# Attention on one core: ScalarE copies the products for the softmax maxima as bf16, VectorE takes maxima of halves

## The chip, the cores and the metric

One core of one Trainium2 chip runs the whole program in one launch. The metric is the device time of the execution in microseconds, median of the runs. A core has TensorE (matrix products, results into PSUM), VectorE, ScalarE and GpSimd (elementwise work), and SyncE, which here issues transfers. Each engine runs its own queue in order; semaphores tie the queues.

## The reference, cut

```python
x = x + attn_a(layernorm(x))     # x: 32 batches x 256 positions x 128; 16 heads of 8
x = x + ffn(layernorm(x))        # 8 experts, the two best per row
x = x + attn_b(layernorm(x))     # a gated recurrence along the positions
x = x + ffn(layernorm(x))
# inside attn_a, for a batch:
scores = einsum('bhqd,bhkd->bhqk', q, k) / sqrt(8) + mask   # causal, a learned bias per head and distance
attn = softmax(scores)
o = einsum('bhqk,bhkd->bhqd', attn, v)
x = x + o @ out_w.T + out_b
x = x + relu(layernorm(x) @ w1.T + b1) @ w2.T + b2
```

## The kernel before

The change lies in `attention`, the first stage, a pipeline over the 32 batches written out by hand: each engine has a `body(b)` that calls short functions in a fixed order, on different batches at a time, and `b` counts up. What a function is called for (`b + 1`, `b - 2`) says how far ahead or behind its batch is. Nothing schedules at build time or run time but these orders and the semaphores.

In `body(b)` TensorE goes through eight rounds, `fill(b, n, j, ...)`, one per pair of heads j. A round makes two things. In `score_banks` come the scores of pair j of batch b, transposed, keys by queries, 2 x 384 columns (the causal part alone), from which the exponentials are taken. In `max_banks` come scores of another pair for a later batch, queries by keys, whose only use is the maximum over the keys. That one gets its biases by six bf16 products with the identity (`bias_for_max`) ahead of the products of q and k. Both banks have one buffer: the next round can't write `max_banks` before its reader has raised `maxed_free`, nor `score_banks` before `scores_free`.

VectorE takes the maxima of each round in `reduce_max` from PSUM, three per head, merges two of them in `merge_max`, and TensorE transposes them (`max_T`). ScalarE writes the negated maxima, rounded, as `maxhi`, VectorE the rest as `maxlo` (both `take_max`), and SyncE's queue spreads the two into rows of the operand `qs` (`spread_max`), so that the products for the scores subtract the maximum.

The biases of the scores go in two ways. For the pairs in `ON_PE`, 3 and 6, TensorE adds them in the bank (`bias_of_scores`, two f32 products per head) and ScalarE takes the exponentials from PSUM. For the other pairs VectorE's `add_mask` adds them and leaves the sum in `ebuf`, from which `exponentials` reads. Four groups of heads are then weighed with the values (`weigh`), turned (`turn`), divided by their sums (`normalise` on VectorE), turned again and projected (`out_T`, `out_proj`). The MLP of batch b - 2 runs in between (`mlp_T`, `mlp_up_1`, `mlp_up_0`, `mlp_down`), as do the projections of batches ahead (`norm_T`, `project_q`, `project_kv`, with ScalarE's `take_values`, `take_upper_k` and others), and the router of batch b - 4.

All these small results share two banks of PSUM, bankT and bankW. Each is used in a fixed turn, here for bankT:

```python
T_USES = {"xmT": 2, "ot": 1, "up": 2, "row": 4, "oT": 1, "max": -1, "project": -3}
```

`takeT("up", c)` makes TensorE wait until all uses ahead of it in this turn have been freed: `mlp_up_1` (the use "up") writes bankT only after `normalise` has freed "ot", which `turn` wrote, and `project_q` ("project") only after "max" is freed.

Of the kernel before, what the change touches and what calls it, by code (L numbers as in the profile page):

```python
# [9 lines left out]
F32 = mybir.dt.float32  # L10
# [9 lines left out]
P = 128  # L20
# [276 lines left out]
def attention(nc, ctx, s, ins, xres, ident, identb, w, z, region, share, slots_dram, pads_dram):  # L297
# [8 lines left out]
    ON_PE = (3, 6)  # L306
# [291 lines left out]
    maxlo = sb("maxlo", [H, 2 * P], F32R)  # L598
# [8 lines left out]
    mx = sb("mx", [P, RING, H, 3])  # L607
    mq = sb("mq", [P, H])
# [34 lines left out]
    hi_ready, lo_ready, maxhi_ready, max_ready = sem("hi_ready"), sem("lo_ready"), sem("maxhi_ready"), sem("max_ready")  # L643
# [48 lines left out]
    def some(n):  # L692
        return n > 0
# [21 lines left out]
    with nc.Block() as block:  # L715

        @block.tensor
        def _(pe):
# [97 lines left out]
            def fill(c, n, j, c_max, n_max, j_max):  # L816
# [6 lines left out]
                if exists(c) and j == 0:  # L823
                    pe.wait_ge(max_spread, 32 * (c + 1))
# [141 lines left out]
            def body(b, n):  # L966
                after, before = (n + 1) % RING, (n - 1) % RING
                fill(b, n, 0, b + 1, after, 3)
                mlp_down(b - 3, 1)
                mlp_T(b - 2)  # L970
                fill(b, n, 1, b + 1, after, 4)
                project_kv(b + 2)
                weigh(b - 1, before, 3)
# [12 lines left out]
                max_T(b + 1, after)  # L986
# [3 lines left out]
                weigh(b, n, 1)  # L990
# [11 lines left out]
        def _(dve):  # L1002
            ch = Chain(dve, vchain)

# [39 lines left out]
            def reduce_max(c, n, j):  # L1044
                if not exists(c):
                    return
                dve.wait_ge(maxed_full, 8 * c + j + 1)
                places = 4 * (2 * j % 4) + j // 2
                nc.vector.reduce_max(mx[:, n, places:places + 5:4, :],  # L1049
                                     max_banks[:, :, 0:BK].rearrange("p h (k c) -> p h k c", k=3), AXX).then_inc(maxed_free, 1)  # L1050

            def merge_max(c, n):
                if not exists(c):
                    return

                if some(c):
                    dve.wait_ge(maxhi_ready, c)
                dve.wait_ge(maxed_free, 8 * c + 8)
                nc.vector.tensor_tensor(mq[:], mx[:, n, :, 0], mx[:, n, :, 1], ALU.max).then_inc(max_ready, 1)

            def take_max(c):
                if not exists(c):
                    return
                dve.wait_ge(maxhi_ready, c + 1)
                nc.vector.scalar_tensor_tensor(maxlo[:], bankTW[0:H, 0, 0:2 * P], -1.0, maxhi[:].bitcast(F32),
                                               ALU.mult, ALU.subtract).then_inc(T_free, 1)
# [134 lines left out]
            def body(b, n):  # L1201
                after, before = (n + 1) % RING, (n - 1) % RING
                reduce_max(b + 1, after, 3)
                add_mask(b, 0)
                finish(b - 3)
                take_low_xm(b - 2)
                sort(b - 5)
                reduce_max(b + 1, after, 4)
                add_mask(b, 1)
                norm_stats(b + 3)  # L1210
                take_k(b + 2)
                add_mask(b, 2)
                reduce_max(b + 1, after, 5)
                normalise(b - 1)
                reduce_max(b + 1, after, 6)
                add_mask(b, 3)
                norm_moments(b + 3, n)
                number(b - 5)
                row_stats(b - 3)
                pick(b - 5)  # L1220
                reduce_max(b + 1, after, 7)
                add_mask(b, 4)
                merge_max(b + 1, after)
                members(b - 5)
                row_moments(b - 3)
                add_mask(b, 5)
                reduce_max(b + 2, before, 0)
                place_a(b - 5)
                take_max(b + 1)
                reduce_max(b + 2, before, 1)  # L1230
                add_mask(b, 6)
                second_norm(b - 1, before)
                second_moments(b - 1)
                place_b(b - 5)
                reduce_max(b + 2, before, 2)
                add_mask(b, 7)
                place_c(b - 5)
                take_q(b + 3)
# [17 lines left out]
        def _(act):  # L1256
# [28 lines left out]

            def take_max(c):
# [4 lines left out]
                if some(c):  # L1291
                    act.wait_ge(max_spread, 32 * c)
                nc.scalar.activation(maxhi[:], bankTW[0:H, 0, 0:2 * P], ACT.Copy, scale=-1.0).then_inc(maxhi_ready, 1)
# [76 lines left out]
            def body(b):  # L1370
                exponentials(b - 1, 7)
                take_xmT(b - 2)
                exponentials(b, 0)
                take_values(b + 2)
                take_upper_k(b + 2)
                take_O(b - 1, 1)
                exponentials(b, 1)
                exponentials(b, 2)
                exponentials(b, 3)
                take_up_1(b - 2)  # L1380
                take_up_0(b - 2)
                take_rowT(b - 4)
                take_logits(b - 4)
                exponentials(b, 4)
                take_oT(b - 1)
                take_norm(b + 3)
                take_max(b + 1)
                exponentials(b, 5)
                exponentials(b, 6)
                take_O(b, 0)  # L1390
                take_upper_q(b + 3)

# [10 lines left out]
        def _(sp):  # L1403
# [20 lines left out]
            def spread_max(c, n):  # L1424
                if not exists(c):
                    return
                sp.wait_ge(maxhi_ready, c + 1)
                sp.dma_start(qs[n][SLOTS - 1:P:LANE, :, :].bitcast(F32), maxhi[:].bitcast(F32)).then_inc(max_spread, 16)
                sp.wait_ge(T_free, useT("max", c) + 1)
                sp.dma_start(qs[n][SLOTS - 1 + LANE // 2:P:LANE, :, :].bitcast(F32), maxlo[:].bitcast(F32)).then_inc(max_spread, 16)  # L1430
# [916 lines left out]
```

## Time and profile before

| | us |
|---|---|
| median of 3 runs | 1530.31 |
| lowest, highest | 1524.97, 1536.55 |
| the profiled execution | 1531.72 |
| its span, first to last instruction | 1530.0 |

In the profile PE is TensorE, PEld its weight loads, DVE VectorE, ACT ScalarE, POOL GpSimd, SP SyncE; L and a number is a line of the kernel. A line of a view by stretches gives the length, the busy us and count of instructions of PE, PEld, DVE, ACT and POOL, the granted clock of TensorE as a share of full speed, the busy share of the transfer engines and GB/s. In a timeline a row is one instruction or several alike, merged, by its start and length; brackets show idle time of the engine ahead of it and what ended that. Products of TensorE overlap: how long a step takes is read from the start of one to the start of the next. An attention stage of 32 bodies takes the time from some 100 to 740 us of the span; experts, recurrence and experts again follow.

### The profile page before, as it was taken

To read this page: it belongs to the slowest core of one execution; us is meant where nothing else is said; L and a number is where in the kernel's file an instruction comes from. 1 tells how busy PE (TensorE), PEld (TensorE's weight loads), DVE (VectorE), ACT (ScalarE), POOL (GpSimd) and SP (SyncE) were. 2 spreads that over 40 slices of the span, in tenths; PEclk is the share of its full clock that TensorE was granted. 3 is DMA by queue.
4 is the path that set the end of the run, shared out by engine and by line. 5 is a ranking of instruction groups with operands and counts; after the bars stand their busy time and mean duration, and the time that the engine had idled before them with its cause. 6 is when DMAs were issued, how large, how long until landed. Compare 5 with 4: busy or idle time off the path is not lost. (4 is left out here: it accounts for less than half of the span.)

```text
span 1530.0 us, 38053 instructions
## 1 busy us (share of the span) xinstructions
PE 1224.5 (80%) x11973; PEld 1020.1 (67%) x11973; DVE 1185.5 (77%) x3798; ACT 797.7 (52%) x1748; POOL 971.0 (63%) x1152
## 2 busy tenths in 40 slices
PE   3688999999999999999853999947676752999950
PEld 2456777777777777777643999945554642999950
DVE  6367888888888889888646888857888864888858
ACT  2135555555555555555513666636666642666630
POOL 4214557777777777776674777753887883777750
PEclk9569999999999999999976999979999875999985
DMA  8120111111111111111043333321222212333338
GB/s 218 48 70 31 46 40 56 59 46 55 55 59 50 55 52 56 61 45 52 17 136 88 102 108 107 107 72 49 76 83 73 76 40 84 97 107 107 107 112 275
DMA packets 101456, 121.47 MB, mean 79 GB/s; under 512 B 18072, under 2 KB 81360, under 8 KB 101008
## 3 DMA queue, kind: packets, MB, share of 16 engines
q1 hardware_dynamic: 70240, 76.38, 16.8%
q0 software_dynamic: 17280, 35.95, 6.9%
q10 hardware_dynamic: 13744, 6.75, 1.6%
q8 instruction: 100, 1.64, 0.4%
q14 instruction: 92, 0.75, 0.2%
HBM read 49.45 MB, written 44.46 MB: 61 GB/s over the span
## 5 line engine op out<-in xcount | busy, mean ns | idle before, releaser
L1049 DVE TENSOR_REDUCE mx<-max_banks 128x6 f32<-128x768 f32 x256 | 244.3, 954 | 79.4 <-PE max_banks L796 78.1
L1306 ACT ACTIVATE region<-ebuf 128x768 f32<-128x768 f32 x192 | 162.4, 846 | 87.7 <-DVE ebuf L1078 86.3
L1078 DVE TENSOR_TENSOR ebuf<-score_banks,region 128x768 f32<-128x768 f32 x192 | 182.4, 950 | 12.8 <-PE score_banks L808 11.3
L1712 POOL DMA_INDIRECT choice_rows<-second_yo,second_xg x142 | 137.2, 966 | 58.8 <-issue 42.1
L1712 POOL DMA_INDIRECT choice_rows<-first_yo,first_xg x142 | 137.0, 965 | 58.8 <-issue 42.1
L1581 POOL DMA_INDIRECT expert_rows<-d_rows,a_d_index x128 | 135.0, 1055 | 33.1 <-issue 19.1
L2128 POOL DMA_INDIRECT expert_rows<-d_rows,z_d_index x128 | 131.5, 1028 | 37.4 <-issue 32.1
L1470 POOL TENSOR_TENSOR rs<-arg,neghalf 128x4 f32<-128x4 f32 x32 | 33.2, 1037 | 176.0 <-DVE arg L1026 176.0
L773 PE MATMUL max_banks<-identb,region 128*128 128x128 bf16 x512 | 104.6, 228 | 13.6 <-DVE mx L1049 13.6
L799 PE MATMUL max_banks<-region_r 32*128 32x256 f32 x512 | 102.0, 393 | 16.2 <-DVE ebuf L1078 10.5
L851 PE MATMUL bankO<-region,vaug 128*32 128x256 f32 (+1 forms) x2048 | 111.6, 336 | 0.0
L775 PE MATMUL max_banks<-identb,region 128*128 128x128 bf16 x512 | 103.6, 226 | 0.0
L777 PE MATMUL max_banks<-identb,region 128*128 128x128 bf16 x512 | 103.6, 226 | 0.0
L812 PE MATMUL score_banks<-region_r 32*128 32x256 f32 x512 | 99.9, 387 | 2.7 <-ACT region L1303 1.9
L1303 ACT ACTIVATE region<-score_banks 128x768 f32<-128x768 f32 x64 | 52.0, 812 | 94.6 <-PE bankO L851 63.7
L1788 ACT ACTIVATE first_silu<-first_bgu,first_biases 128x256 f32<-128x256 f32 x142 | 67.5, 475 | 51.8 <-issue 31.0
L1788 ACT ACTIVATE second_silu<-second_bgu,second_biases 128x256 f32<-128x256 f32 x142 | 67.5, 475 | 51.0 <-issue 29.5
L1824 DVE SCALAR_TENSOR_TENSOR first_hT<-first_bgu,first_biases,first_silu 128x256 f32<-128x256 f32 x142 | 68.2, 483 | 26.9 <-ACT first_silu L1788 20.4
L1824 DVE SCALAR_TENSOR_TENSOR second_hT<-second_bgu,second_biases,second_silu 128x256 f32<-128x256 f32 x142 | 68.1, 483 | 26.6 <-ACT second_silu L1788 19.9
L1739 PE MATMUL first_bgu<-first_xhi,first_whi 128*128 128x256 f32 x284 | 86.9, 306 | 0.0
L1739 PE MATMUL second_bgu<-second_xhi,second_whi 128*128 128x256 f32 x284 | 86.6, 305 | 0.0
L799 PEld LDWEIGHTS max_banks<-region_r 32*128 32x128 f32 x512 | 50.0, 189 | 48.3 <-DVE ebuf L1078 14.2
(341 smaller groups left out, 4399.4 us busy)
## 6 DMA issues: line engine op xcount, KB each, us to landing
region_r<-region_r SPq DMA_DIRECT2D x192, 128.0 KB
first_xg<-expert_rows SPq DMA_DIRECT2D x71, 132.0 KB
second_xg<-expert_rows SPq DMA_DIRECT2D x71, 132.0 KB
z_rows<-choice_rows SPq DMA_DIRECT2D x32, 256.0 KB
c_rows<-choice_rows SPq DMA_DIRECT2D x16, 512.0 KB
out<-xres ACTq DMA_DIRECT2D x16, 256.0 KB
choice_rows<-first_yo,first_xg POOLq DMA_INDIRECT x142
choice_rows<-second_yo,second_xg POOLq DMA_INDIRECT x142
```

The costliest lines, as they stand in the source:

```text
L773: nc.tensor.matmul(max_banks[:, hh, 0:P], biasb[:, h, P:2 * P], identb[:], start=True, stop=False, skip_group_check=True)
L799: last = nc.tensor.matmul(max_banks[:, hh, 0:2 * P], qs[n][rows(h), h // 4, P:2 * P], ks[n][rows(h), h // 4, :], start=False, stop=True, s ...
L851: last = nc.tensor.matmul(bankO[VW * i:VW * (i + 1), g // 2, out:lo + 2 * P], vaug[:, n, kt, h, :], p32[:, (h // 2) % 4, h % 2, cols], sta ...
L1049: nc.vector.reduce_max(mx[:, n, places:places + 5:4, :], max_banks[:, :, 0:BK].rearrange("p h (k c) -> p h k c", k=3), AXX).then_inc(maxed ...
L1078: nc.vector.tensor_tensor(ebuf[:, half_of_ebuf(c, j), :, :], score_banks[:, :, 0:BK], bias32[:, plain(j), :], ALU.add).then_inc(scores_fre ...
L1306: nc.scalar.activation(p32[:, j % 4, :, :], ebuf[:, half_of_ebuf(c, j), :, :], ACT.Exp).then_inc(exped, 1)
L1581: pool.indirect_dma_start(slots_dram, bass.IndirectOffsetOnAxis(ap=d.index[:, m % 2, k, t:t + 1], axis=0), d.rows[:, (2 * m + t // 2) % DE ...
L1712: pool.indirect_dma_start(choice_dram, bass.IndirectOffsetOnAxis(ap=xg[:, i % G, t, E:E + 1].bitcast(I32), axis=0), yo[:, i % 4, t, :], No ...
L1739: nc.tensor.matmul(dst, wh[:, at], xhi[:, i % 2, :], start=True, stop=False)
L1788: nc.scalar.activation(act_[:, f, :], bgu[i % 2 * NF + f][:, 0:2 * P], ACT.Silu, bias=biases[:, i % 4, f:f + 1]).then_inc(silu_done, 1)
L1824: nc.vector.scalar_tensor_tensor(hT[:, i % 4, f, :], bgu[i % 2 * NF + f][:, 2 * P:4 * P], biases[:, i % 4, NF + f:NF + f + 1], act_[:, f, ...
L2128: pool.indirect_dma_start(slots_dram, bass.IndirectOffsetOnAxis(ap=d.index[:, m % 2, k, t:t + 1], axis=0), d.rows[:, (2 * m + t // 2) % DE ...
```

## The change

`ON_PE` is empty: every pair's biases are added by `add_mask`, and TensorE makes no `bias_of_scores`. `reduce_max` from PSUM is gone. ScalarE's new `copy_for_max` copies a round's products from `max_banks` to `copied` in SBUF as bf16 and frees the bank. VectorE then takes maxima of halves in SBUF: `fold_keys` (the two blocks of keys of the later queries), `fold_half` (128 to 64), both in three groups of pairs (`FOLDS`), `fold_on` (64 to 32 to 16) for all heads at once, and a `reduce_max` of 16 for the 32 sets. The maxima are bf16, so one part holds them: `maxlo` and its transfer are gone, ScalarE's `take_max` frees bankT, and `max_T` is two bf16 products with the identity. The orders of all three bodies are new.

```diff
-    ON_PE = (3, 6)
+    ON_PE = ()
...
+    mx = sb("mx", [P, 2, H], BF16)
+    copied = sb("copied", [P, H, BK], BF16)
+    fold = sb("fold", [P, H, 2, P // 2], BF16)
+    FOLDS = ((0, 3), (3, 6), (6, 8))
...
-                nc.tensor.transpose(bankTW[0:H, 0, 0:P], mx[:, n, :, 2], ident[:])
-                nc.tensor.transpose(bankTW[0:H, 0, P:2 * P], mq[:], ident[:]).then_inc(T_full, 1)
+                nc.tensor.matmul(bankTW[0:H, 0, 0:P], mx[:, 1, :], identb[:], start=True, stop=True)
+                nc.tensor.matmul(bankTW[0:H, 0, P:2 * P], mx[:, 0, :], identb[:], start=True, stop=True).then_inc(T_full, 1)
...
+            def fold_keys(c, g):
+                first, past = FOLDS[g]
+                dve.wait_ge(maxed_free, 8 * c + past)
+                at = slice(2 * first, 2 * past)
+                marks[g] = ch.mark(nc.vector.tensor_tensor(copied[:, at, P:2 * P], copied[:, at, 0:P], copied[:, at, P:2 * P], ALU.max))
...
+            def fold_half(c, g):
+                halves = copied[:, at, P:BK].rearrange("p h (q c) -> p h q c", q=2)
+                ch.wait(marks[g])
+                nc.vector.tensor_tensor(fold[:, at, :, :], halves[:, :, :, 0:P // 2], halves[:, :, :, P // 2:P],
+                                        ALU.max).then_inc(folded, 1)
...
+            def fold_on(c, width):
+                if width == P // 4:
+                    dve.wait_ge(folded, len(FOLDS) * (c + 1))
+                else:
+                    ch.wait(marks[P // 2])
+                two = fold[:].rearrange("p h q c -> p (h q) c")
+                marks[2 * width] = ch.mark(nc.vector.tensor_tensor(two[:, :, 0:width], two[:, :, 0:width], two[:, :, width:2 * width],
+                                                                   ALU.max))
...
+            def reduce_max(c, width):
+                ch.wait(marks[2 * width])
+                nc.vector.reduce_max(mx[:].rearrange("p q (g a) -> p a g q", g=4),
+                                     fold[:].rearrange("p (a g) q c -> p a g q c", g=4)[:, :, :, :, 0:width], AXX).then_inc(max_ready, 1)
...
+            def copy_for_max(c, j):
+                act.wait_ge(maxed_full, 8 * c + j + 1)
+                g = sum(j >= past for first, past in FOLDS)
+                if some(c) and j == FOLDS[g][0]:
+                    act.wait_ge(folded, len(FOLDS) * (c - 1) + g + 1)
+                nc.scalar.copy(copied[:, 2 * j:2 * j + 2, :], max_banks[:, :, 0:BK]).then_inc(maxed_free, 1)
...
-                nc.scalar.activation(maxhi[:], bankTW[0:H, 0, 0:2 * P], ACT.Copy, scale=-1.0).then_inc(maxhi_ready, 1)
+                nc.scalar.activation(maxhi[:], bankTW[0:H, 0, 0:2 * P], ACT.Copy, scale=-1.0).then_inc(T_free, 1)
```

The orders, at the three places that the prediction speaks of. On VectorE, the middle of a body, before: `take_k`, the addition of pair 2, a reduction, `normalise` (RECIPROCAL and `onrm`), a reduction and the start of `norm_moments`.

```order
L1041 SCALAR_TENSOR_TENSOR region_r<-bankTW,bqk,region_r 128x256
L1078 TENSOR_TENSOR ebuf<-score_banks,region 128x768
L1049 TENSOR_REDUCE mx<-max_banks 128x2x3
L1087 RECIPROCAL rden<-bankTW 128x32
L1089 TENSOR_TENSOR onrm<-bankTW,rden 128x128 x2
L1049 TENSOR_REDUCE mx<-max_banks 128x2x3
L1020 BN_AGGR mv<-stats 128x2 x2
```

Now, from `take_k` on: the additions of pairs 2 and 3 (`ebuf`), with `norm_moments` and `row_stats` between, and `normalise` behind them.

```order
L1043 SCALAR_TENSOR_TENSOR region_r<-bankTW,bqk,region_r 128x256
L1096 TENSOR_TENSOR ebuf<-score_banks,region 128x768
L1022 BN_AGGR mv<-stats 128x2 x2
L1027 TENSOR_SCALAR arg<-mv 128x2
L1028 TENSOR_SCALAR arg<-mv 128x2
L1158 BN_STATS stats<-xres 128x6 x2
L1096 TENSOR_TENSOR ebuf<-score_banks,region 128x768
L1105 RECIPROCAL rden<-bankTW 128x32
L1107 TENSOR_TENSOR onrm<-bankTW,rden 128x128 x2
```

`normalise` stood two instructions behind the addition of pair 2 and ahead of anything of round 3; now it is behind the addition of pair 3, which needs round 3. On ScalarE, from `take_values` (`vaug`) to the end of the MLP's results (`hT`), `take_rowT` (`dT`) and what follows it, before:

```order
L1279 COPY vaug<-bankTW 128x32x8
L1284 ACTIVATE region_r<-bankTW,bqk 128x256
L1315 COPY outT<-bankO 128x512
L1306 ACTIVATE region<-ebuf 128x768 x2
L1303 ACTIVATE region<-score_banks 128x768
L1341 ACTIVATE hT<-bankTW,b 128x256 x2
L1332 ACTIVATE hT<-bankTW,b 128x256 x2
L1358 COPY dT<-bankTW 128x256
L1367 COPY a_d_logits<-bankTW 128x16
```

Now, with `copied` the copies for the maxima and `region<-ebuf` the exponentials of pairs 1 to 3:

```order
L1296 COPY vaug<-bankTW 128x32x8
L1301 ACTIVATE region_r<-bankTW,bqk 128x256
L1333 ACTIVATE region<-ebuf 128x768
L1311 CAST copied<-max_banks 128x768
L1333 ACTIVATE region<-ebuf 128x768
L1311 CAST copied<-max_banks 128x768
L1368 ACTIVATE hT<-bankTW,b 128x256 x2
L1359 ACTIVATE hT<-bankTW,b 128x256 x2
L1333 ACTIVATE region<-ebuf 128x768
L1385 COPY dT<-bankTW 128x256
L1311 CAST copied<-max_banks 128x768
```

The copies that free `max_banks` for rounds 3, 4 and 5 stand behind exponentials and the MLP's results. On TensorE, around the transposes of the maxima, before: `out_T`, `norm_T`, `max_T` (`mx`, `mq`), `rank`, then round 6, and behind it `out_proj`, a `weigh` and `project_q`.

```order
L879 MATMUL bankTW<-ident,onrm 128x128 x2
L735 MATMUL bankTW<-ident,xn 128x128 x2
L762 MATMUL bankTW<-ident,mx 16x128
L763 MATMUL bankTW<-ident,mq 16x128
L212 MATMUL bankTW<-a_d_member,beforeb 128x32
```

Now, behind round 6: `out_proj`, `max_T`, `project_q` and the first bias product of round 7.

```order
L889 MATMUL bankTW<-wo,oT 128x128 x2
L763 MATMUL bankTW<-identb,mx 16x128
L764 MATMUL bankTW<-identb,mx 16x128
L745 MATMUL bankTW<-xnT,wqkv 128x256
L774 MATMUL max_banks<-identb,region 128x128
```

`max_T` moved from ahead of round 6 to directly ahead of `project_q`, which uses the same bank.

## Rows read from the trace of the kernel before

**Rows 1.** The stretch 400 to 500 us: busy us of five engines, clock, DMA

```profile
400.00:500.00 100.00, 94.42 (x1158) 73.24 (x1150) 88.73 (x233) 56.07 (x106) 71.00 (x95) 1.00 0.17 57
```

**Rows 2.** One line, `merge_max`, 200 to 700 us: ns min/median/max, first and last start

```profile
L1059 DVE TENSOR_TENSOR mq<-mx x24: 167/170/176, 202.0 to 696.0; 128x16 f32<-128x16 f32 x24
```

**Rows 3.** The timeline of TensorE in one body: start us, us, line, out<-in

```profile
410.02 0.66 PE L864 MATMUL bankTW<-ident,outT 128*128 128x128 f32 x4 [0.58 <-ACT outT L1315]
...
410.99 0.45 PE L787 MATMUL score_banks<-biashi,identr 128*128 128x384 f32 x1
...
411.86 0.23 PE L773 MATMUL max_banks<-identb,region 128*128 128x128 bf16 x1
...
412.30 0.38 PE L799 MATMUL max_banks<-region_r 32*128 32x256 f32 x2
...
412.68 0.39 PE L919 MATMUL bankTW<-xmhi,region_r 128*128 128x256 f32 x1
...
414.19 0.23 PE L773 MATMUL max_banks<-identb,region 128*128 128x128 bf16 x1
...
415.01 0.44 PE L945 MATMUL bankTW<-ident,d_rows 128*128 128x128 f32 x2
...
416.64 0.22 PE L773 MATMUL max_banks<-identb,region 128*128 128x128 bf16 x1
...
418.45 0.27 PE L762 MATMUL bankTW<-ident,mx 128*16 128x128 f32 x1 [0.33 <-ACT oT L1349]
```

**Rows 4.** VectorE's groups, 100 to 700 us: xcount | busy us, mean ns | idle before

```profile
L1049 DVE TENSOR_REDUCE mx<-max_banks 128x6 f32<-128x768 f32 x224 | 213.7, 954 | 51.8 <-PE max_banks L796 50.6
L1078 DVE TENSOR_TENSOR ebuf<-score_banks,region 128x768 f32<-128x768 f32 x168 | 159.6, 950 | 5.7 <-PE score_banks L808 4.3
...
L1065 DVE SCALAR_TENSOR_TENSOR maxlo<-bankTW,maxhi 16x256 fp32r<-16x256 f32 x28 | 11.3, 403 | 0.0
```

**Rows 5.** ScalarE's groups, 100 to 700 us, the same columns

```profile
L1306 ACT ACTIVATE region<-ebuf 128x768 f32<-128x768 f32 x168 | 142.2, 846 | 69.4 <-DVE ebuf L1078 68.1
L1303 ACT ACTIVATE region<-score_banks 128x768 f32<-128x768 f32 x55 | 44.7, 812 | 79.2 <-PE bankO L851 52.9 <-PE score_banks L808 26.3
```

**Rows 6.** VectorE's groups, 740 to 1530 us, the same columns

```profile
L1813 DVE CAST first_wlo<-region_r 128x512 fp32r x71 | 30.4, 427 | 0.2 <-issue 0.2
...
L2052 DVE TENSOR_TENSOR z_val<-z_gate,z_relu 128x256 f32<-128x256 f32 x32 | 13.6, 425 | 1.1
...
L1657 DVE TENSOR_TENSOR region_r<-region,region_r 128x512 fp32r<-128x512 f32 x8 | 5.7, 714 | 0.3
...
L278 DVE TENSOR_REDUCE first_t_ex<-first_t_ge 1x72 f32<-1x576 f32 x1 | 0.7, 741 | 0.0
```

**Rows 7.** ScalarE's groups, 0 to 100 us, the same columns

```profile
L443 ACT CAST region<-region 128x512 bf16<-128x512 f32 x6 | 3.7, 616 | 14.5 <-DVE region L502 14.5
```

**Rows 8.** The timeline of VectorE in the body of rows 3

```profile
411.72 0.35 DVE L1087 RECIPROCAL rden<-bankTW 128x32 f32<-128x32 f32 x1
412.10 0.49 DVE L1089 TENSOR_TENSOR onrm<-bankTW,rden 128x128 f32<-128x128 f32 x2
```

**Rows 9.** The timeline of ScalarE in that body

```profile
408.74 0.37 ACT L1279 COPY vaug<-bankTW 128x256 f32<-128x256 f32 x1 [1.55 <-PE bankO L851]
409.01 0.48 ACT L1284 ACTIVATE region_r<-bankTW,bqk 128x256 fp32r<-128x256 f32 x1
...
413.69 0.84 ACT L1341 ACTIVATE hT<-bankTW,b 128x256 f32<-128x256 f32 x2
```

**Rows 10.** The timeline of SP's queue in that body

```profile
419.27 0.57 SPq L1428 DMA_DIRECT2D region_r<-maxhi  x1
```

**Rows 11.** The transfers, 418 to 424 us in 40 slices: busy tenths

```profile
DMA  0000085004000000120002000000009200001000
```

**Rows 12.** GpSimd's groups, 100 to 700 us, the columns of rows 4

```profile
L1481 POOL TENSOR_SCALAR xn<-xres,mv,rs 128x128 f32<-128x128 f32 x56 | 44.0, 792 | 3.0
```

**Rows 13.** The stretch 1100 to 1140 us, the columns of rows 1

```profile
1100.00:1140.00 40.00, 27.66 (x159) 21.89 (x159) 35.20 (x191) 26.31 (x77) 32.45 (x33) 0.96 0.26 79
```

More of the change, by code:

```diff
@@ L968, in body @@
                 fill(b, n, 0, b + 1, after, 3)
+                weigh(b - 1, before, 3)
                 mlp_down(b - 3, 1)
+                fill(b, n, 1, b + 1, after, 4)
                 mlp_T(b - 2)
-                fill(b, n, 1, b + 1, after, 4)
                 project_kv(b + 2)
-                weigh(b - 1, before, 3)
                 fill(b, n, 2, b + 1, after, 5)
@@ L985, in body @@
                 norm_T(b + 3)
-                max_T(b + 1, after)
+                weigh(b, n, 1)
                 rank(b - 5)
@@ L989, in body @@
                 out_proj(b - 1)
-                weigh(b, n, 1)
+                max_T(b + 1, after)
                 project_q(b + 3)
@@ L1003, in _ @@
             ch = Chain(dve, vchain)
+            marks = {}
             def norm_stats(c):
@@ L1202, in body @@
                 after, before = (n + 1) % RING, (n - 1) % RING
-                reduce_max(b + 1, after, 3)
                 add_mask(b, 0)
+                fold_keys(b + 1, 0)
                 finish(b - 3)
+                fold_half(b + 1, 0)
+                add_mask(b, 1)
+                norm_stats(b + 3)
                 take_low_xm(b - 2)
                 sort(b - 5)
-                reduce_max(b + 1, after, 4)
-                add_mask(b, 1)
-                norm_stats(b + 3)
                 take_k(b + 2)
                 add_mask(b, 2)
-                reduce_max(b + 1, after, 5)
+                norm_moments(b + 3, n)
+                row_stats(b - 3)
+                add_mask(b, 3)
                 normalise(b - 1)
-                reduce_max(b + 1, after, 6)
-                add_mask(b, 3)
-                norm_moments(b + 3, n)
                 number(b - 5)
-                row_stats(b - 3)
+                add_mask(b, 4)
+                fold_keys(b + 1, 1)
+                row_moments(b - 3)
                 pick(b - 5)
-                reduce_max(b + 1, after, 7)
-                add_mask(b, 4)
-                merge_max(b + 1, after)
+                fold_half(b + 1, 1)
                 members(b - 5)
-                row_moments(b - 3)
+                fold_keys(b + 1, 2)
+                fold_half(b + 1, 2)
                 add_mask(b, 5)
-                reduce_max(b + 2, before, 0)
+                fold_on(b + 1, P // 4)
                 place_a(b - 5)
-                take_max(b + 1)
-                reduce_max(b + 2, before, 1)
+                fold_on(b + 1, P // 8)
+                reduce_max(b + 1, P // 8)
                 add_mask(b, 6)
@@ L1233, in body @@
                 second_moments(b - 1)
+                take_q(b + 3)
+                add_mask(b, 7)
                 place_b(b - 5)
-                reduce_max(b + 2, before, 2)
-                add_mask(b, 7)
                 place_c(b - 5)
-                take_q(b + 3)
                 place_d(b - 5)
```

57 lines of the change are left out of this document (27 added, 30 removed).

## The prediction

> **What bounds the kernel now.** I read the stretches first, then one body of the attention stage on TensorE, then who it waits for. In the steady stretch TensorE is busy 94.4 of 100 us, VectorE 88.7, ScalarE 56.1, and the granted clock is 1.00 [rows 1]. A body is 21.48 us: `merge_max` comes once in each, 24 times from 202.0 to 696.0, so 23 bodies in 494 us [rows 2]. TensorE thus idles 5.6% of 21.48, 1.2 us a body; the rest, 20.3 us, is its own work, nearly back to back. So the body's length is TensorE's work plus what TensorE must wait for, and I follow the change there. In [rows 3] the reader sees the step of a round: biases at 411.86, products at 412.30 (0.44 later), the next job at 412.68 (0.38 later). The consumers of a round start when its products end, 0.49 after the products begin.
>
> **What leaves TensorE.** `bias_of_scores` ran from 410.99 to 411.86 [rows 3], 0.87 us, in rounds 3 and 6: 1.74 us a body gone. The two transposes of the maxima become two bf16 products; the old ones show 0.27 us each from start to end and overlap [rows 3], so this is worth 0 to 0.1. TensorE's work becomes 20.3 - 1.8 = 18.5 us. Had nothing else changed, the body would be 18.5 + 1.2 = 19.7.
>
> **What VectorE loses and gains.** Out: eight reductions at 0.954 and `take_max` at 0.403 [rows 4], and `merge_max` at 0.170 [rows 2]: 8.2 us. In: two additions of biases at 0.950 [rows 4], 1.9 us, and the maxima of halves. These have no row in the trace of before (two bf16 operands in SBUF), so bounds: by elements, the nearest two-input rows are 0.425 for 256 and 0.714 for 512 f32 elements [rows 6], so 1.13 ns per element, 1.00 for 768 and 1.29 for 1024; by bytes a bf16 element is half as dear: 0.57 for 768, 0.43 for 512, 0.71 for 1024. VectorE's rate isn't one per element: a one-input cast of 512 from SBUF takes 0.427 [rows 6]. I take the byte price, since the two read streams carry half the bytes, and keep the other end. The last reduction reads 512 elements; one of 576 takes 0.741 [rows 6], so 0.67. Sum by bytes: 4 x 0.57 + 2 x 0.43 + 0.71 + 0.43 + 0.67 = 4.9; by elements 4 x 1.00 + 2 x 0.71 + 1.29 + 0.71 + 0.67 = 8.1. From 88.7% of 21.48 = 19.1 us VectorE goes to 17.7 or 20.9 us, below the body's length found here either way. The Trainium skill (VectorE: DVE Perf Modes, The perf-mode tier table) says that a bf16 `tensor_tensor` in SBUF reaches twice the rate of f32 and `tensor_reduce` never does; by it the sum is the byte one, by the f32 rows alone it is the other. No run here shows it yet.
>
> **What ScalarE gains.** Eight copies of 768 elements from PSUM, each like the exponential from PSUM at 0.812 [rows 5]; a bf16 result costs nothing extra that shows (512 elements from SBUF in 0.616 [rows 7]). That is 6.5 us on 56.1% of 21.48 = 12.0: 18.5 us, 84% of the new body. It isn't the bound by sum, but its queue is strict, and copies stand in it behind instructions that wait.
>
> **The new waits of TensorE.** I walked one body with the rows' durations, in the new orders. On VectorE and ScalarE an instruction that needn't wait starts some 0.1 us before the last one ends (408.74 + 0.37 against 409.01 [rows 9]).
>
> Wait 1, `normalise` behind `add_mask(b, 3)`. `mlp_up_1` needs bankT free of `turn`'s result, which `normalise` takes. Before, `normalise` ran ahead of round 3's addition and was done when TensorE came (412.59 against 412.68 [rows 3, 8]). Now it stands behind `add_mask(b, 3)`, which needs round 3. From round 3's products: 0.49 to the addition, 0.95 for it, less 0.09 overlap, then the reciprocal and the first of two products, 411.72 to about 412.38 (both end at 412.59 [rows 8]), 0.66, and 0.05 for the signal: 2.06. TensorE is there at 0.38. It waits 1.7 us, whatever else happens; nothing hides it, since `mlp_up_0` and round 4 queue behind.
>
> Wait 2, round 3's biases behind `copy_for_max(b + 1, 5)`. From the start of round 2's biases: `project_kv` ends 0.07 later, then ScalarE does `take_values` 0.37, `take_upper_k` 0.48, `exponentials(b, 1)` 0.85 [rows 5, 9], and only then the copy, 0.81: done at 2.3. TensorE has 0.44 + 0.38 + 0.97 for `turn` (410.02 to 410.99 [rows 3]) = 1.79 until it wants the bank. Wait 0.6 with the signal.
>
> Wait 3, round 5 behind `copy_for_max(b + 1, 7)`. From `mlp_up_1`'s start: ScalarE's `take_up_1` starts 1.01 later (412.68 to 413.69 [rows 3, 9]); `take_up_0` can't start before 1.74, after TensorE's 1.51; then 0.84, 0.85 (`exponentials(b, 3)`, ready long ago), 0.37 and 0.81, less the overlaps: 4.3. TensorE: 1.51 (412.68 to 414.19), round 4 0.82, and 1.63 for `row_T`, `weigh` and `router` (415.01 to 416.64 [rows 3]): 3.96. Wait 0.4.
>
> Wait 4, the maxima's end. VectorE's chain from round 4's products: 0.49, `add_mask(b, 4)` 0.95, two and two maxima, `row_moments`, `add_mask(b, 5)`, two more maxima and the reduction, by the byte price 6.6 us; TensorE is through `out_proj` at 6.3 with wait 3: 0.3 to 0.4. Then `project_q` needs bankT back from ScalarE's `take_max`: 0.27 to the transpose's end, 0.37 as `take_values` of as many elements [rows 9], two signals: 0.6 beyond its own issue. Before, a `weigh` stood between. Together 1.0.
>
> Waits that I price at nothing: `finish` and `take_low_xm` on VectorE lie ahead of round 2's need by 0.5; round 6 clears `add_mask(b, 5)` by 0.5. On SP one transfer of maxima goes: issued at 419.27 [rows 10], it moves some 1.2 us later (the seventeenth slice, of 0.15 us each [rows 11]), and the scores that need it follow 3.5 us behind `take_max` now; if that cover were gone, it would cost what is beyond 3.5 us.
>
> **Sum.** 18.5 + 1.7 + 0.6 + 0.4 + 1.0 = 22.2 us against 21.48: +0.7 a body, 32 bodies: +23 us. The setup loses two casts that no queue waits for: 0 to -1. The profiled execution took 1531.7 (span 1530.0, 1.7 around it), 1.4 over the median, so from the median 1530.3 + 23 = **1553 us**.
>
> **Rivals.**
> Faster: the waits take no more than before's 1.2 us, the body is 19.7, 32 x -1.8 = -57, 1473 us. For it: TensorE is the fullest engine and 1.74 us of its work goes. Against: wait 1 is a chain of three operations with rows. It decides if waits 1 to 4 stay under 2.5 us together.
> Same: waits 2 to 4 are half as long, since ScalarE overlaps more than 0.1 us or VectorE's chain is shorter; the body is 21.2, -9 us, 1521, or up to the 1% bound.
> The maxima cost their elements' price. Then the chain of wait 4 grows by 0.43 x 2 + 0.29 x 2 + 0.58 + 0.28 = 2.3, nearly all of it on the path: 32 x 2.2 = +70 more, 1623 us.
> VectorE and GpSimd hinder each other. For it: GpSimd's normalising instructions take 0.79 us each [rows 12] and it is busy 71% [rows 1]; if each of the six maxima in the chain waited for half of one with that chance, that is 6 x 0.71 x 0.4 = 1.7 us, +54, 1607. Against: `merge_max` has two SBUF inputs and took 167 to 176 ns in 24 cases [rows 2]. The Trainium skill (SBUF — State Buffer, Who interferes with whom) states that a VectorE instruction with two SBUF inputs contends with a GpSimd instruction that reads SBUF, which speaks against this change; those 24 cases show none of it.
> The clock falls, since TensorE would be busy 83%, not 94%. A later stretch with 69% busy has a mean grant of 0.96 [rows 13], so a twelfth of the time at 1.2 GHz instead of 2.4; that stretches 18.5 us of work to 18.5 / 0.96 = 19.3, 0.75 us a body, 24 us: 1577.
>
> **How the numbers follow.** Forecast 0.52; same 0.22; faster 0.10; elements' price 0.06; GpSimd 0.04; clock 0.06. About 1% (15 us) is what a measurement of this kernel can tell from no change; the forecast's own spread (waits known to 0.4 us a body, 13 us) puts a tenth of the chance under that bound as well. Faster 0.10, within 1% 0.31, slower 0.59. The range leaves out most of faster and the two dearest cases: 1516 to 1596.
>
> **What would show it.** Right: in the stretch 200 to 700 TensorE's products of `mlp_up_1` follow idle time of some 1.7 us ended by VectorE's `onrm`; the first bias product waits for ScalarE's copies; `project_q` waits for `maxhi`; the body is near 22 us; the maxima of 768 take near 0.57. Wrong: `mlp_up_1` without a wait, or maxima near 1 us, or a clock below 1.00 between 200 and 700.

## The result, and the profile after

The changed kernel takes 1573.48 us (median of 9 runs, 1569.38 to 1574.29) against 1530.46 of the kernel before (10 runs): 1.0273 times as long, interval 1.0253 to 1.0292, or 43 us. The forecast was +23 us; the direction was right, the size about half.

First the stretch views of the kernel after; the columns are those of [rows 1], to which the first line answers. The second covers 200 to 700 us.

```profile
400.00:500.00 100.00, 85.66 (x1027) 65.35 (x1025) 76.17 (x227) 76.83 (x134) 70.86 (x88) 0.93 0.15 51
200.00:700.00 500.00, 431.56 (x5191) 330.10 (x5189) 384.97 (x1108) 384.68 (x669) 351.99 (x439) 0.94 0.14 49
```

TensorE, VectorE and GpSimd are no busier than before, and ScalarE has taken on the copies (76.83 against 56.07). No engine is full, so waits decide. And the granted clock, 1.00 before, is 0.94. The last reduction of the maxima comes once per body, and answers to [rows 2]:

```profile
L1083 DVE TENSOR_REDUCE mx<-fold x22: 693/694/695, 200.3 to 687.9; 128x32 bf16<-128x512 bf16 x22
```

21 bodies in 487.6 us: 23.22 us a body, 1.74 more than before. Over the whole stage, GpSimd's `ysum`, once per batch, gives the balance (one line of the kernel before, then of the kernel after: ns min/median/max, first and last start):

```profile
L1538 POOL TENSOR_TENSOR ysum<-y,xb x32: 720/724/735, 123.7 to 778.9; 128x256 f32<-128x256 f32 x32
```
```profile
L1571 POOL TENSOR_TENSOR ysum<-y,xb x32: 718/897/907, 115.8 to 824.9; 128x256 f32<-128x256 f32 x32
```

From the first to the last, 31 bodies, 655.2 us became 709.1: +53.9. The first comes 7.9 earlier, and what follows the last is 0.6 shorter. Together +45.4, which is the difference of the two spans (1575.4 and 1530.0).

Whom TensorE waited for from 200 to 700 us (us in total, times, longest):

```profile
PE bankTW L920 <- DVE onrm L1107: 35.3, 21, 1.7
PE bankTW L745 <- ACT maxhi L1320: 12.2, 22, 0.6
PE bankTW L763 <- DVE mx L1083: 8.5, 22, 0.7
PE max_banks L774 <- ACT copied L1311: 4.7, 21, 0.2
```

In this order: wait 1, the two halves of wait 4, and a wait for a copy. Each comes once a body: 1.68, 0.55, 0.39 and 0.22 us. Wait 1 in VectorE's timeline and then TensorE's, in the places of [rows 8] and [rows 3]:

```profile
400.73 0.96 DVE L1096 TENSOR_TENSOR ebuf<-score_banks,region 128x768 f32<-128x768 f32 x1 [0.21 <-PE score_banks L809]
401.60 0.35 DVE L1105 RECIPROCAL rden<-bankTW 128x32 f32<-128x32 f32 x1
401.98 0.49 DVE L1107 TENSOR_TENSOR onrm<-bankTW,rden 128x128 f32<-128x128 f32 x2
```
```profile
402.33 0.39 PE L920 MATMUL bankTW<-xmhi,region_r 128*128 128x256 f32 x1 [1.68 <-DVE onrm L1107]
...
403.26 0.28 PE L910 MATMUL bankTW<-xmhi,region_r 128*128 128x256 f32 x1
...
403.55 0.41 PE L908 MATMUL bankTW<-xmhi,region_r 128*128 128x256 f32 x1
403.76 0.41 PE L910 MATMUL bankTW<-xmhi,region_r 128*128 128x256 f32 x1
```

The addition of round 3 ends at 401.69, the division follows, and TensorE, idle for 1.68 us, starts `mlp_up_1` at 402.33, just as walked. What I had not taken into the sum stands a microsecond later: the same product, 0.28 us at 403.26, takes 0.41 at 403.76. The stretches around it (last three columns: clock, DMA share, GB/s):

```profile
402.30:403.40 1.10, 1.07 (x9) 1.07 (x10) 0.72 (x9) 0.06 (x1) 1.04 (x2) 1.00 0.13 45
403.40:404.20 0.80, 0.80 (x7) 0.71 (x5) 0.00 (x0) 0.78 (x2) 0.68 (x1) 0.50 0.00 0
404.20:405.60 1.40, 1.40 (x15) 1.10 (x14) 0.00 (x0) 1.17 (x3) 0.42 (x1) 0.50 0.15 48
405.60:407.30 1.70, 1.70 (x23) 0.83 (x19) 1.50 (x3) 1.37 (x3) 0.00 (x0) 0.64 0.00 0
407.30:410.00 2.70, 2.69 (x42) 1.91 (x38) 2.63 (x10) 2.35 (x6) 2.13 (x3) 1.00 0.00 0
```

TensorE idles 1.68 us, works again at 2.4 GHz (grant 1.00), falls to 1.2 GHz (0.50) some 1.1 us after it has started, though it is busy throughout, and is back before 407.30. The same view in steps of 0.1 us shows 18 such falls between 200 and 700 us, some 3.4 us each, and none in the kernel before. Of the 21 idle pieces of wait 1, 16 have a fall that begins between their last half microsecond and 1.2 us behind them, and five have none; two falls begin elsewhere.

**Theory.** Waits 1 and 4 are the forecast's, and wait 1 costs twice: 1.7 us itself, and some 1.0 us a body since TensorE's clock falls behind that idle piece. **Rivals.** The clock falls for TensorE's lower busy share as such, wherever its idle time lies; or the body is bound by VectorE's and ScalarE's work, and waits that go come back elsewhere; or one of the two parts (all biases by VectorE; copies and halves) is dear by itself.

### The profile page after: what moved, and what is told of

It reads as the page before. It is cut to its first block and busy times, and to the rows that moved or that the text cites. A ratio compares the mean times of both kernels' runs of the same rounds, so it can differ in the third digit from the quotient of the medians.

```text
span 1575.4 us, 37950 instructions
## 1 busy us (share of the span) xinstructions
PE 1211.4 (77%) x11717; PEld 1005.5 (64%) x11717; DVE 1145.5 (73%) x3828; ACT 980.0 (62%) x2002; POOL 1001.6 (64%) x1152
## 5 line engine op out<-in xcount | busy, mean ns | idle before, releaser
L1096 DVE TENSOR_TENSOR ebuf<-score_banks,region 128x768 f32<-128x768 f32 x256 | 243.9, 953 | 147.9 <-PE score_banks L809 139.8
L1333 ACT ACTIVATE region<-ebuf 128x768 f32<-128x768 f32 x256 | 216.9, 847 | 40.8 <-DVE ebuf L1096 36.2
L1311 ACT CAST copied<-max_banks 128x768 bf16<-128x768 f32 x256 | 204.8, 800 | 60.1 <-PE max_banks L797 55.8
L774 PE MATMUL max_banks<-identb,region 128*128 128x128 bf16 x512 | 109.1, 235 | 18.4 <-ACT copied L1311 17.0
L852 PE MATMUL bankO<-region,vaug 128*32 128x256 f32 (+1 forms) x2048 | 116.9, 349 | 0.4 <-ACT region L1333 0.3
L776 PE MATMUL max_banks<-identb,region 128*128 128x128 bf16 x512 | 108.0, 233 | 0.0
L778 PE MATMUL max_banks<-identb,region 128*128 128x128 bf16 x512 | 107.8, 233 | 0.0
L813 PE MATMUL score_banks<-region_r 32*128 32x256 f32 x512 | 104.7, 406 | 1.9 <-DVE ebuf L1096 1.9
L1580 POOL TENSOR_TENSOR rs<-arg,neghalf 128x2 f32<-128x2 f32 x32 | 31.3, 977 | 106.7 <-DVE arg L1167 106.6
L1857 DVE SCALAR_TENSOR_TENSOR first_hT<-first_bgu,first_biases,first_silu 128x256 f32<-128x256 f32 x142 | 68.0, 483 | 28.2 <-ACT first_silu L1821 22.2
L852 PEld LDWEIGHTS bankO<-region,vaug 128*32 128x32 f32 x2048 | 55.7, 114 | 42.9 <-issue 15.6
L1773 PE MATMUL first_bgu<-first_xhi,first_wlo 128*128 128x256 f32 x284 | 81.1, 286 | 0.0
```

Source lines behind the costliest of these rows:

```text
L774: nc.tensor.matmul(max_banks[:, hh, 0:P], biasb[:, h, P:2 * P], identb[:], start=True, stop=False, skip_group_check=True)
L776: nc.tensor.matmul(max_banks[:, hh, P:2 * P], biasb[:, h, 0:P], identb[:], start=False, stop=False, skip_group_check=True)
L852: last = nc.tensor.matmul(bankO[VW * i:VW * (i + 1), g // 2, out:lo + 2 * P], vaug[:, n, kt, h, :], p32[:, (h // 2) % 4, h % 2, cols], sta ...
L1096: nc.vector.tensor_tensor(ebuf[:, half_of_ebuf(c, j), :, :], score_banks[:, :, 0:BK], bias32[:, plain(j), :], ALU.add).then_inc(scores_fre ...
L1311: nc.scalar.copy(copied[:, 2 * j:2 * j + 2, :], max_banks[:, :, 0:BK]).then_inc(maxed_free, 1)
L1333: nc.scalar.activation(p32[:, j % 4, :, :], ebuf[:, half_of_ebuf(c, j), :, :], ACT.Exp).then_inc(exped, 1)
```

## The experiments

Ratios stand against the kernel before in runs on the same chip. The body is worked out from the last reduction of the maxima (`merge_max` in before and bias_part_alone), the clock is the mean from 200 to 700 us.

| Kernel | us | ratio, interval | body us | clock |
|---|---|---|---|---|
| before | 1530.46 | 1 | 21.48 | 1.00 |
| after | 1573.48 | 1.0273 [1.0253, 1.0292] | 23.22 | 0.94 |
| normalise_first | 1489.88 | 0.9725 [0.9708, 0.9741] | 20.32 | 0.99 |
| spin_in_gap | 1540.95 | 1.0057 [1.0036, 1.0078] | 22.18 | 0.99 |
| spin_elsewhere | 1593.53 | 1.0399 [1.0382, 1.0417] | 23.85 | 0.96 |
| spin_half | 1541.86 | 1.0066 [1.0045, 1.0087] | 22.19 | 0.99 |
| project_later | 1550.87 | 1.0117 [1.0089, 1.0144] | 22.40 | 0.96 |
| act_order_only | 1554.88 | 1.0181 [1.0152, 1.0211] | 22.59 | 0.95 |
| all_reordered | 1491.74 | 0.9767 [0.9741, 0.9794] | 20.48 | 1.00 |
| bias_part_alone | 1586.09 | 1.0375 [1.0347, 1.0404] | 23.51 | 0.96 |
| max_part_alone | 1587.63 | 1.0400 [1.0344, 1.0455] | 23.88 | 0.93 |
| normalise_and_project | 1480.19 | 0.9647 [0.9613, 0.9680] | 20.00 | 0.99 |
| three_moves | 1475.51 | 0.9628 [0.9598, 0.9659] | 19.84 | 0.99 |
| exp3_between | 1476.89 | 0.9629 [0.9595, 0.9663] | 19.84 | 0.99 |

**Without wait 1: normalise_first.** In VectorE's order `normalise(b - 1)` moves back ahead of all that needs round 3, which it doesn't need itself.

```diff
                 add_mask(b, 2)
+                normalise(b - 1)
                 norm_moments(b + 3, n)
...
                 add_mask(b, 3)
-                normalise(b - 1)
```

> normalise(b - 1) moves ahead of norm_moments, so ahead of the addition of pair 3; nothing else. My theory: wait 1 alone holds TensorE 1.7 us a body, and that idle piece also brings the clock down, which costs about 1.0 us a body more. Both go: the clock is 1.00 in the steady stretch, the body falls from 23.2 to about 20.5 us, the time by up to 32 x 2.7 = 86, to 1487. Rival A: the clock falls because TensorE is less busy as a whole; then wait 1's 1.7 us goes and the clock still dips: about 1519. Rival B: another engine is just behind wait 1, and the time stays within 1% of 1573.

1489.88 us, 84 less than after. The stretch 200 to 700 and the longest of TensorE's waits in it:

```profile
200.00:700.00 500.00, 462.90 (x5881) 350.68 (x5881) 435.28 (x1253) 430.55 (x757) 399.83 (x495) 0.99 0.16 55
PE bankTW L745 <- ACT maxhi L1320: 12.8, 23, 0.6
PE bankTW L763 <- DVE mx L1083: 7.5, 24, 0.5
PE max_banks L774 <- ACT copied L1311: 5.7, 24, 0.5
```

The wait for `onrm` is gone, the other three are within 0.1 us a body of what they were, the clock is 0.99, and a body is 2.90 shorter: 1.68 of that is the wait, 1.2 went with it. VectorE and ScalarE now reach 87 and 86% without having bound the kernel at 77, so they weren't the bound.

**Wait 1 kept, its idle time filled: spin_in_gap, spin_elsewhere, spin_half.** Products whose results nobody reads are put on TensorE: 24 in the gap ahead of `mlp_up_1`; the same 24 ahead of round 3, so that the gap stays; 12 in the gap, so that a part of it stays. The first of them:

```diff
+            def spin(c):
+                if not exists(c):
+                    return
+                for _ in range(24):
+                    nc.tensor.matmul(bankO[:, 1, 0:P], identb[:], identb[:], start=True, stop=True, skip_group_check=True)
...
                 fill(b, n, 3, b + 1, after, 6)
+                spin(b - 1)
                 mlp_up_1(b - 2)
```

In spin_elsewhere `spin(b - 1)` stands one line higher, and in spin_half `range(12)`.

> 24 bf16 products of the identity with itself, into a bank half that is free there, stand between round 3 and mlp_up_1, about 1.3 us of the 1.7 us that TensorE waits for normalise. They compute nothing that is used. My theory: the idle piece brings the clock down; filled, the clock is 1.00 in the steady stretch and the time falls by about 1.0 us a body, 32 us, to 1541, although wait 1's chain is as long as before. Rival: the clock is not what costs beyond the waits; the time stays at 1573 within 1%.

> The same 24 products, but ahead of round 3, so that the idle piece behind it stays at 1.7 us. TensorE is as busy as in the run with the products in the gap. My theory (the idle piece counts): the clock still dips and the body is longer by the products less the small wait there, 1.1 us: 1573 + 35 = 1608. Rival A (the busy share counts): the clock stays at 1.00 and the time is about 1576.

> The changed kernel with 12 instead of 24 unused products in the gap behind round 3: an idle piece of about 1.0 us a body is left. TensorE does half as much extra work as in the run with 24 products ahead of round 3, where the clock's mean was 0.96. My theory (the length of the idle piece decides): the clock stays at 1.00, 1541. Rival (the busy share decides): the mean is 0.95 to 0.96 and the time 1558 to 1566.

Stretch and the row of wait 1 for each, first spin_in_gap, then spin_elsewhere, then spin_half:

```profile
200.00:700.00 500.00, 462.47 (x5969) 355.48 (x5961) 400.88 (x1156) 397.53 (x699) 369.21 (x458) 0.99 0.15 52
PE bankTW L920 <- DVE onrm L1114: 5.4, 23, 0.2
```
```profile
200.00:700.00 500.00, 437.94 (x5544) 342.71 (x5544) 373.89 (x1073) 372.51 (x650) 342.83 (x425) 0.96 0.14 48
PE bankTW L920 <- DVE onrm L1114: 35.2, 21, 1.7
```
```profile
200.00:700.00 500.00, 446.92 (x5685) 340.28 (x5682) 400.85 (x1155) 396.88 (x696) 370.26 (x461) 0.99 0.15 52
PE bankTW L920 <- DVE onrm L1114: 20.9, 23, 0.9
```

With the gap full of useless work `mlp_up_1` comes no earlier, yet a body is 22.18 us, 1.04 less than after, and the clock is 0.99: that microsecond goes with the clock (0.2 of it stands in TensorE's other waits, 1.4 us a body after and 1.1 here), and 22.18 is the 22.2 of the forecast. Half the filling, with an idle piece of 0.9 us left, is as good. The same products elsewhere leave the piece at 1.7 and the clock at 0.96, with 13 falls; their kernel is the slower one, 1593.5, by their own work and by a clock that still falls. It lies between the two expectations (1608 and 1576).

So all but 2 of the 18 falls go when the piece is filled, and as many with half the filling. These three runs alone don't part the piece from the busy share, since products in the gap also make TensorE the busier: 92.5 and 89.4%, against 87.6 in spin_elsewhere. Two kernels shown further down do. In max_part_alone TensorE is busy 90.8% (some 90% by estimate without the 35 us that a mean clock of 0.93 adds to 500), more than in spin_half, and its clock is 0.93; in bias_part_alone it is busy 84.0%, less than the 86.3 of after, and its clock is 0.96. The busy share as such thus doesn't set the clock. The length of the piece alone doesn't either: pieces of 1.7 us go with 0.94 after and with 0.96 in spin_elsewhere. How the two combine stays open.

**The other waits: project_later, act_order_only.** The first puts `project_q`, `take_q` and `take_upper_q` one place later, behind round 7's job on each engine, so that `project_q` doesn't follow straight on `max_T`. The second changes ScalarE's order alone: the copy for round 3 ahead of an exponential, and an exponential ahead of the MLP's results.

```diff
-                project_q(b + 3)
                 fill(b, n, 7, b + 2, before, 2)
+                project_q(b + 3)
```
```diff
-                exponentials(b, 1)
                 copy_for_max(b + 1, 5)
+                exponentials(b, 1)
...
+                exponentials(b, 3)
                 take_up_1(b - 2)
                 take_up_0(b - 2)
-                exponentials(b, 3)
```

> project_q moves behind round 7 on TensorE, and with it take_upper_q and take_q one place on on ScalarE and VectorE. The wait of project_q for take_max (0.55 us a body in the trace of after) is hidden by round 7. My theory: waits of TensorE add up, so -0.55 x 32 = -18, 1555, with the clock dipping as before since the idle piece behind round 3 stays. Rival B: the engines behind are the bound, no change within 0.5%.

> The two moves on ScalarE alone, wait 1 left in place. exponentials(b, 3) fits into the 1.9 us in which ScalarE waits for mlp_up_1. My theory: wait 2 (0.25 us in the trace) goes, wait 3 goes but VectorE's chain to the last reduction, which starts at round 4's products, takes most of it back as a longer wait 4: -0.3 to -0.5 us a body, 1557 to 1564. Rival: the waits of ScalarE's queue cost nothing, 1573 within 0.5%.

project_later: 1550.87 us, 23 less than after; a body 0.82 less, of which the wait for `maxhi`, 0.55, is gone, and the clock is 0.96 instead of 0.94. act_order_only: 1554.88 us, 19 less, a body 0.63 less; the wait for the copy is gone, with the wait for `maxhi` unchanged and wait 1 slightly longer (38.8 us in 22 times, 1.76 each). Both gave more than the wait they removed, again beside a somewhat better clock (0.96 and 0.95).

**All of them, and a miss: all_reordered, then three_moves.** all_reordered is normalise_first, project_later and act_order_only in one.

> normalise ahead of norm_moments, project_q behind round 7, and on ScalarE copy_for_max(b + 1, 5) ahead of exponentials(b, 1) and exponentials(b, 3) ahead of take_up_1: all four waits treated at once. With normalise alone moved the body was 20.3 us and TensorE still waited 0.56 us a body for take_max, 0.33 for the last reduction and 0.25 for a copy. My theory: the first and the last of these go, -0.8 x 32 = -26 from 1490: about 1464. Rival: VectorE or ScalarE, both busy 86 to 87% there, are now as near as TensorE, and the time stays within 1% of 1490.

1491.74 us, no better than normalise_first, and 28 above the expectation. The time alone would suit the rival, that VectorE and ScalarE bind now. The trace doesn't: TensorE has one new wait (the stretch and the wait's row from 200 to 700, then TensorE's and ScalarE's timelines).

```profile
200.00:700.00 500.00, 455.21 (x5863) 346.61 (x5861) 438.05 (x1243) 424.12 (x755) 386.95 (x493) 1.00 0.16 54
PE bankTW L946 <- ACT hT L1368: 27.9, 25, 1.2
```
```profile
410.46 0.41 PE L946 MATMUL bankTW<-ident,d_rows 128*128 128x128 f32 x2 [1.16 <-ACT hT L1368]
```
```profile
408.74 0.84 ACT L1333 ACTIVATE region<-ebuf 128x768 f32<-128x768 f32 x1 [0.92 <-DVE ebuf L1096]
409.49 0.82 ACT L1368 ACTIVATE hT<-bankTW,b 128x256 f32<-128x256 f32 x2
```

`row_T` needs the bank from which ScalarE's `take_up_1` reads (409.49), and this now stands behind the exponential of pair 3 (408.74), which itself waits 0.92 us for VectorE: 1.1 us a body, made by my second move on ScalarE. This piece of 1.1 to 1.2 us comes in every body, with TensorE busy 91.0%, and the clock doesn't fall once. So three kernels without it: normalise_and_project, without either move on ScalarE; three_moves, with the copy's move alone; and exp3_between, three_moves with that exponential between `take_up_1` and `take_up_0`.

> normalise first and project_q behind round 7, ScalarE otherwise as in the changed kernel. In the run with all four moves the wait for take_max was gone, but row_T waited 1.16 us for the MLP's results, since exponentials(b, 3) stood ahead of them. My theory: that move alone spoiled the run; without it the body is 20.3 - 0.56 = 19.8 us, 1490 - 18 = 1472. Rival: VectorE and ScalarE, over 86% busy, hold the body at 20.3 whatever the order, 1490 within 0.5%.

> As the run before with copy_for_max(b + 1, 5) ahead of exponentials(b, 1) as well, so all moves but that of exponentials(b, 3). My theory: 0.25 us a body more, 1464. Rival: 1490 within 0.5%, or the exponential put back makes the addition of pair 3 late and nothing is won against the run before.

> As three_moves with exponentials(b, 3) between take_up_1 and take_up_0. bankT is then free for row_T in time, and copy_for_max(b + 1, 7) comes no later. My theory: bankW is freed 0.75 us later, but router needs it only after row_T and a weigh, so the time is that of three_moves within 0.5%. Rival: router waits for it, up to 0.5 us a body, 16 us more.

1480.19, 1475.51 and 1476.89 us. three_moves is the fastest kernel of the study, 0.9628 times the time before [0.9598, 0.9659]; its stretch, and the longest of TensorE's waits:

```profile
200.00:700.00 500.00, 471.70 (x5957) 355.74 (x5949) 440.81 (x1255) 432.40 (x766) 404.59 (x504) 0.99 0.16 54
PE bankTW L763 <- DVE mx L1083: 9.1, 25, 0.5
...
PE max_banks L774 <- ACT copied L1311: 0.5, 1, 0.5
```

TensorE is busy 94.3%, as before the change, in a body of 19.84 us. The wait for `row_T` is gone without the move, so the engines' work wasn't what held all_reordered. The 8 us by which normalise_and_project misses its expectation and the 11 us of three_moves are not placed. exp3_between changes nothing that shows, as expected: `router` waits 0.17 us a body for ScalarE there (4.2 us in 24 times), and the body is the same.

**The two parts alone: bias_part_alone, max_part_alone.** The first is the kernel before with `ON_PE = ()`, so that VectorE adds every bias and also still reduces the maxima from PSUM. The second is the kernel after with `ON_PE = (3, 6)`: TensorE adds two pairs' biases again (a scratch region is cut to 9728 words, which changes no work).

```diff
-    ON_PE = (3, 6)
+    ON_PE = ()
```

> The kernel before with every bias by VectorE and nothing else of the change: TensorE's work falls by 1.74 us a body, VectorE's grows by two additions, 1.9 us on 19.1, to 21.0 of a body of 21.5. My theory: VectorE becomes the fullest engine and the body is 21.5 to 22.3 us: 1530 to 1556, no gain from TensorE's relief. Rival: TensorE's work decides, 1475.

> The changed kernel with the biases of pairs 3 and 6 by TensorE as before. There is no addition of pair 3 on VectorE, so normalise doesn't wait for round 3. My theory: wait 1 is gone and TensorE does 1.74 us more; these cancel, and the clock is 1.00: the body is 1.0 us shorter than in the changed kernel, 22.2, the time about 1541. Rival: wait 1 isn't made by the addition of pair 3; then 1573 + 56 = 1629.

Both came out above the expectations, 1586.09 and 1587.63 us, and slower than the whole change. First bias_part_alone: its stretch, TensorE's longest waits from 200 to 700, and what ScalarE does ahead of the longest; then the stretch and the longest wait of max_part_alone, and its timelines of TensorE and of ScalarE there:

```profile
200.00:700.00 500.00, 419.91 (x5114) 316.43 (x5114) 436.67 (x1111) 252.24 (x493) 324.31 (x429) 0.96 0.14 49
PE bankTW L945 <- ACT hT L1341: 27.4, 22, 1.2
PE max_banks L773 <- DVE mx L1049: 26.1, 41, 0.8
```
```profile
411.99 0.84 ACT L1306 ACTIVATE region<-ebuf 128x768 f32<-128x768 f32 x1 [2.77 <-DVE ebuf L1078]
```
```profile
200.00:700.00 500.00, 454.23 (x5203) 342.79 (x5204) 338.17 (x1027) 375.10 (x651) 342.88 (x425) 0.93 0.14 48
PE max_banks L800 <- ACT region L1330: 27.3, 21, 1.3
```
```profile
412.36 0.39 PE L800 MATMUL max_banks<-region_r 32*128 32x256 f32 x2 [1.30 <-ACT region L1330]
...
414.37 0.22 PE L774 MATMUL max_banks<-identb,region 128*128 128x128 bf16 x1
...
414.67 0.32 PE L776 MATMUL max_banks<-identb,region 128*128 128x128 bf16 x1
```
```profile
410.77 0.84 ACT L1359 ACTIVATE hT<-bankTW,b 128x256 f32<-128x256 f32 x2
411.48 0.83 ACT L1330 ACTIVATE region<-score_banks 128x768 f32<-128x768 f32 x1
```

In bias_part_alone VectorE is the fullest engine, as expected (87.3%, TensorE 84.0), and two rounds a body wait for its reductions. `row_T` waits behind ScalarE's queue: `take_up_1` stands behind the exponential of pair 3, which waits 2.77 us for VectorE's addition. The new orders go with the change, and the old ones don't suit this half of it, so the run doesn't price it. In max_part_alone wait 1 is gone, as the theory said (no row for `onrm`), since VectorE has no addition in round 3 there; but round 4 waits 1.30 us a body for ScalarE's exponential from PSUM, queued behind the MLP's results, and here too the products slow down some 2 us after it (0.22 against 0.32) and the mean clock is 0.93. An idle piece from another cause is followed by the same fall, in every body; that this piece brings it was not tried by filling it. So each half, alone, makes a long piece of its own, and neither run shows one half as the cause.

## Why the prediction was near, and where it was short

**Right, by its steps.** Wait 1 is 1.68 (1.7 forecast), by the chain walked. Wait 4 is 0.39 + 0.55 = 0.94 (1.0). TensorE's own work is 18.7 us a body (18.5): 94.3% of 19.84 in three_moves, which does the same work at a clock of 0.99. The copies take 0.800 us (0.81). And the maxima have the price by bytes; VectorE's groups from 100 to 700, with columns as in [rows 4]:

```profile
L1053 DVE TENSOR_TENSOR copied<-copied 128x768 bf16<-128x768 bf16 x52 | 29.0, 558 | 0.0
...
L1074 DVE TENSOR_TENSOR fold<-fold 128x1024 bf16<-128x1024 bf16 x26 | 17.8, 684 | 0.0
...
L1053 DVE TENSOR_TENSOR copied<-copied 128x512 bf16<-128x512 bf16 x26 | 10.9, 418 | 0.0
```

0.558, 0.684 and 0.418, where 0.57, 0.71 and 0.43 were taken; the last reduction takes 0.694 (0.67). That rival is out. The Trainium skill (VectorE: DVE Perf Modes, The perf-mode tier table) gives bf16 `tensor_tensor` in SBUF twice f32's rate; the trace comes near it, with 0.418 here for 512 elements against the 0.714 of f32 in [rows 6], 1.7 times.

**Too high.** Wait 2 is 0.22, not 0.6: from the start of round 2's biases (420.53 in one body) the copy ends 2.37 us later (2.3 forecast), but TensorE asks for the bank at 2.17, not 1.79. Wait 3 doesn't come: the wait for a copy comes once a body, and goes when the copy for round 3 alone is moved (three_moves). Together 0.8 too much; work and small waits that I had not priced, 0.2 + 0.3, make up part of that, so 22.2 came out as measured in spin_in_gap partly by errors that cancel.

**What failed: the step that counted the body at a full clock.** The clock was among the rivals, with 0.06, priced by a later stretch's mean grant at 0.75 us a body and a time of 1577; the forecast held it at 1.00. It fell, and on top of the waits: spin_in_gap puts it at 1.04 us a body. By busy time it comes to about as much: TensorE is busy 431.56 of 500 us, 20.0 us of 23.22, for 18.7 us of work, so 1.3 of stretching. The body is then 18.7 of work, 1.3 of clock and 3.2 idle, where I had 18.5 + 3.7. I had treated the clock as a question of the mean busy share, apart from the waits; spin_in_gap, where all but 2 of 18 falls go with the idle piece, shows that wait 1 brings it. The likeliest case should have held both. The prediction's own list has a clock below 1.00 among the signs of being wrong, and that sign came. That the rival's 1577 lies nearest the measured time is partly luck: its 0.75 a body came from a mean grant and is short of 1.04, and the ramp, which no sum had, takes 8 us off.

**The ramp.** The first batch was through 7.9 us earlier, which the sum had not. The first `ysum` starts at 112.9 in three_moves, 119.1 in max_part_alone and 123.3 in bias_part_alone, so the maxima's part has a share in it; which edit wasn't tried further. So in the profiled runs +53.9 for the bodies became +45.4.

**VectorE and GpSimd.** The rival had VectorE's maxima wait. They don't show it, at means near the byte price; some of GpSimd's instructions are longer instead. Its groups from 100 to 700 us, first of the kernel before, then of the kernel after; `xn` is the group of [rows 12], and `d_rows` is of the same operation and size:

```profile
L1561 POOL TENSOR_SCALAR d_rows<-xres,mv,rs 128x128 f32<-128x128 f32 x52 | 40.9, 792 | 2.7
...
L1538 POOL TENSOR_TENSOR ysum<-y,xb 128x256 f32<-128x256 f32 x27 | 19.6, 725 | 35.2 <-DVE xres L1123 35.2
```
```profile
L1594 POOL TENSOR_SCALAR d_rows<-xres,mv,rs 128x128 f32<-128x128 f32 x48 | 51.1, 1067 | 2.5
...
L1514 POOL TENSOR_SCALAR xn<-xres,mv,rs 128x128 f32<-128x128 f32 x52 | 40.9, 792 | 2.8
...
L1571 POOL TENSOR_TENSOR ysum<-y,xb 128x256 f32<-128x256 f32 x26 | 23.2, 892 | 38.5 <-DVE xres L1141 38.5
```

`d_rows` went from 0.792 to 1.067 and `ysum` from 0.725 to 0.892, while `xn` kept its 0.792. What grew runs beside the maxima: in one body `d_rows` lasts from 408.95 to 411.13, and VectorE's maxima into `fold` start at 408.74, 409.95 and 410.84; `xn`, from 401.77 to 403.34, has none beside it. The rule of the Trainium skill (SBUF — State Buffer, Who interferes with whom), that a VectorE instruction with two SBUF inputs contends with GpSimd's reads, thus shows here, on GpSimd's side. That it is the maxima is supported by the two halves: in bias_part_alone, which has none of them, `ysum` has its old median, 723 ns, and in max_part_alone, which has them, its mean is 892. No wait of TensorE names GpSimd, so it costs nothing that shows.

## What to carry to other kernels

In a pipeline of strict queues price a reorder by what now stands ahead of the instruction that frees a buffer: one `normalise` placed behind an addition that it doesn't need turned a change worth -42 us (normalise_first) into one of +43. Keep TensorE's idle time in short pieces where it is nearly full: a wait of 1.7 us in each body cost 1.0 us more through the clock, and 0.9 us cost none that shows; between them the runs differ (1.16 us went with a clock of 1.00, 1.30 with 0.93). When a new order misses, look for the new wait in the trace before blaming the engines' sums: all_reordered looked like a bound and was one misplaced exponential.

## What the hardware showed that I had not expected

In the body shown TensorE's clock fell to 1.2 GHz although it had been working again for 1.1 us, behind an idle piece of only 1.68 us in a kernel in which it was 86% busy; it stayed there for some 3 us, busy all the time, and this came back 18 times in 500 us, for a mean of 0.94. With the piece at 0.9 or filled the mean was 0.99, at 89 and 92% busy; yet a piece of 1.30 us went with 0.93 at 91% busy (max_part_alone), and one of 1.16 us with 1.00, also at 91% (all_reordered). And maxima of bf16 halves on VectorE came with GpSimd instructions beside them that are 23 to 35% longer (0.892 and 1.067 us), while they kept their own price.
